# Nine dense spans instead of seven in a graph kernel's second layer, with three PSUM accumulators

**Profile.** How to read it: one execution, slowest core, us unless ns; L and a number is a source line. 1 busy time by engine, 2 the same in 40 slices (tenths; PEclk the granted TensorE clock), 3 DMA queues, 4 the chain that set the end, 5 groups by cost and what they waited for, 6 DMA issues and landing times.

```text
span 1113.1 us, 19456 instructions
## 1 busy us (share of the span) xinstructions
PE 965.8 (87%) x6859; PEld 887.5 (80%) x6859; DVE 629.2 (57%) x1873; ACT 235.9 (21%) x703; POOL 781.7 (70%) x932
## 2 busy tenths in 40 slices
PE   7999799898999998898999898789878788886886
PEld 6888577788988898897898787679777677776776
DVE  3576425765556565475675345557546655555643
ACT  4555300122212122122121121212111111110111
POOL 4534377677777777777777777746777777777774
PEclk9999855798989898899898898889899998899998
DMA  6411233333433333333333333423333333333332
GB/s 202 127 57 53 79 106 102 88 108 105 115 105 108 111 105 108 111 106 113 108 107 111 108 105 107 122 81 95 111 112 113 111 104 112 112 111 113 109 105 80
DMA packets 61670, 118.18 MB, mean 106 GB/s; under 512 B 13765, under 2 KB 37962, under 8 KB 61578
## 3 DMA queue, kind: packets, MB, share of 16 engines
q0 software_dynamic: 35232, 96.25, 30.1%
q1 hardware_dynamic: 26154, 20.44, 5.9%
q10 hardware_dynamic: 192, 0.27, 0.1%
HBM read 103.88 MB, written 13.03 MB: 105 GB/s over the span
## 4 chain that ended last, share of the span: by engine, by line
POOL 57%; issue 19%; PE 18%; DVE 3%; DMA 2%; ACT 1%; SPq 1%; ACTq 0%; DVEq 0%; POOLq 0%
POOL msgs L628 31%; POOL msgs L645 23%; PE bank L1643 3%; PE bank L1534 3%; PE bank L1526 3%; PE bank L1780 2%; PE bank L1801 2%; POOL rstd L607 1%; POOL rstd L614 1%; PE bank L1716 1%; PE bank L1791 1%; PE bank L1715 1%; PE bank L1663 0%; PE bank L1814 0%; DVE ysum L1127 0%
## 5 line engine op out<-in xcount | busy, mean ns | idle before, releaser
L628 POOL DMA_INDIRECT msgs<-msg_table,gidx x416 | 400.9, 964 | 142.3 <-issue 123.4
L645 POOL DMA_INDIRECT msgs<-g_table,got_i x318 | 307.5, 967 | 108.8 <-issue 92.8
L1643 PE MATMUL bank<-oh,msgs 128*128 128x80 f32 x1664 | 238.6, 305 | 31.0 <-DMA msgs<-msg_table,gidx 30.9
L1643 PEld LDWEIGHTS bank<-oh,msgs 128*128 128x128 f32 x1664 | 229.3, 221 | 40.2 <-DMA msgs<-msg_table,gidx 29.6
L1780 PE MATMUL bank<-oh,msgs 128*128 128x128 f32 x1272 | 172.6, 286 | 61.4 <-DMA msgs<-g_table,got_i 55.1
L1780 PEld LDWEIGHTS bank<-oh,msgs 128*128 128x128 f32 x1272 | 158.0, 198 | 74.7 <-issue 52.9
L1320 DVE TENSOR_SCALAR oh<-bank,got_s,got_w 128x128 f32<-128x128 f32 x318 | 109.1, 403 | 80.1 <-PE bank L1780 79.9
L1165 DVE TENSOR_TENSOR aggT<-aggT,bank 128x160 f32 x52 | 16.6, 319 | 156.1 <-PE bank L1643 156.1
L1314 DVE TENSOR_SCALAR shared<-bank,near_dst 128x128 f32<-128x128 f32 x175 | 60.2, 344 | 68.1 <-PE bank L1791 67.7
L1801 PE MATMUL bank<-e_mem,shared 128*128 128x128 f32 x700 | 92.3, 295 | 3.9 <-DMA shared<-g_table 3.9
L1801 PEld LDWEIGHTS bank<-e_mem,shared 128*128 128x128 f32 x700 | 90.5, 212 | 4.2 <-issue 4.1
(11 more groups left out here) (278 smaller groups left out, 1207.3 us busy)
## 6 DMA issues: line engine op xcount, KB each, us to landing
msgs<-msg_table,gidx POOLq DMA_INDIRECT x416, 2.7
msg_table<-yrow SPq DMA_DIRECT2D x50, 128.0 KB, 1.7
msgs<-g_table,got_i POOLq DMA_INDIRECT x318, 2.7
g_table<-aggT SPq DMA_DIRECT2D x25, 128.0 KB, 2.3
out_dram<-ih_raw SPq DMA_DIRECT2D x12, 256.0 KB, 2.7
xr<-in_x_dram SPq DMA_DIRECT2D x1, 1792.0 KB
xr<-in_x_dram SPq DMA_DIRECT2D x1, 896.0 KB, 5.3
shared<-g_table SPq DMA_DIRECT2D x7, 128.0 KB, 2.2
```

The lines of the kernel that those rows point to most:

```text
L628: pool.indirect_dma_start(msgs[:, b, j, :], None, msg_table, bass.IndirectOffsetOnAxis(ap=gidx[:, t:t + 1], axis=0)).then_inc(s_gathered[b ...
L645: pool.indirect_dma_start(slot_msg[:, 3 * (c % 6) + n, :], None, table, bass.IndirectOffsetOnAxis(ap=got_i[:, t:t + 1], axis=0)).then_inc( ...
L1643: last = pe.matmul(bank[b][:, k * P:k * P + width], msgs[:, b, j, k * P:(k + 1) * P], oh[:, b, j, 0:width], start=(j == 0), stop=(j == GRO ...
```

**Timings so far.**

| what | value |
|---|---|
| median of three runs | 1114.51 us |
| profiled execution, its time | 1114.97 us |
| profiled execution, its span | 1113.1 us |
| mean granted TensorE clock | 0.903 of 2.4 GHz |
| busy share of the span: TensorE, GpSimd, VectorE, ScalarE | 87%, 70%, 57%, 21% |
| chain that ended last, share of GpSimd | 57%, with a further 19% "issue" |
| chain: gathers of the first layer (L628), of the second (L645) | 31%, 23% |

**Computes.**

```python
h = jnp.maximum(_layernorm(x), 0.0)
x = x + L0(h, src, dst, edge_type_2)                      # first layer: messages, gates, MLP
h = jnp.maximum(_layernorm(x), 0.0)
msg = edge_val[:, None] * h[edge_col]                     # edge_row = src, edge_col = dst (dst is sorted)
aggr = segment_sum(msg, edge_row) + (1.0 + eps) * h
r = jnp.maximum(jnp.maximum(aggr @ W1 + b1, 0.0) @ W2 + b2, 0.0)
x = x + (r - mean(r)) * scale * rsqrt(var(r) + 1e-10) + offset
```

**Patch.**

`CAP` goes from 13 to 12 and `SPARSE` from 311 to 281 tiles, so the sparse part has 24 x 12 + 6 = 294 places instead of 318, and the dense part nine spans of 15 tiles instead of seven. The nine pieces of a block are built in three groups (4, 4, 1) instead of two (4, 3); the last one lies in the spare half of a bank. Three banks take turns as the sum, so a block's dense products may come two blocks later. The g rows of the spans are loaded in three groups, after the stores of tile 22, 23 and 24, instead of all after the last; the first block's first pieces are built and multiplied between the last node tiles' work. The gathers read the first 18 tiles of the g table instead of 19.

```diff
-CAP = 13
+CAP = 12
-SPARSE = 311
+SPARSE = 281
...
-    READY = 19
+    READY = 18
+    WINDOWS_AT = ((NT - 2, 0, 7), (NT - 1, 7, 8), (NT, 8, 9))
...
+        total = [bank[n][:, 0:D] for n in range(3)]
-        HALVES = ((0, 4), (4, ND))
+        PIECES = ((0, 4), (4, 8), (8, ND))
+        def pieces_at(v, h):
+            last = 2 if v == 0 else 5 if v < 3 else (v + 1) % 3
+            return (bank[6][:, :], bank[3][:, :], bank[last][:, D:D + P])[h]
...
                     store_g(w)
-                sp.wait_ge(s_got, 2)
-                sp.wait_ge(s_gstored, 16 * NT)
-                for n in range(ND):
-                    first = sp.value_load(...)
-                    sp.dma_start(l_window[:, n, :], g_table[bass.ds(first, P), :]).then_inc(l_win, 16)
+                    for group, (stored, a, b) in enumerate(WINDOWS_AT):
+                        if stored == w + 1:
+                            sp.wait_ge(s_got, 2)
+                            sp.wait_ge(s_gstored, 16 * stored)
+                            for n in range(a, b):
+                                first = sp.value_load(...)
+                                sp.dma_start(l_window[:, n, :], g_table[bass.ds(first, P), :]).then_inc(l_win[group], 16)
...
 # VectorE, the last two node tiles
                 chunk_one_hot(3)
+                pairs(0, 0)
                 residual(w)
...
                 chunk_one_hot(6)
+                pairs(0, 1)
                 residual(w)
+                pairs(0, 2)
+                finish_scale(w)
                 chunk_one_hot(7)
-                finish_scale(w)
                 own_part(w)
-                pairs(0, 0)
-                pairs(0, 1)
...
 # TensorE, from the last node tile on
                 chunk(3)
+                own_rows(1)
                 chunk(4)
                 turn1(w - 1)
+                build(0, 0)
                 mlp1(w)
...
-                own_rows(1)
                 chunk(5)
                 mlp3(w)
                 chunk(6)
+                pe.wait_ge(s_x2, NT)
+                build(0, 1)
+                pe.wait_ge(s_tg, NT)
+                build(0, 2)
+                chunk(7)
+                pe.wait_ge(l_adjout, 3)
+                own_rows(2)
                 turn1(w)
-                chunk(7)
+                chunk(8)
                 g_product(w)
-                for h in range(2):
-                    build(0, h)
-                chunk(8)
-                for h in range(2):
-                    build(1, h)
+                dense(0, 0, 7)
+                build(1, 0)
                 chunk(9)
-                dense(0)
+                dense(0, 7, 8)
+                build(1, 1)
+                build(1, 2)
+                chunk(10)
+                dense(1, 0, 8)
+                build(2, 0)
+                chunk(11)
+                dense(0, 8, 9)
+                dense(1, 8, 9)
+                build(2, 1)
+                build(2, 2)
...
 # TensorE, v > 3: a block's dense product after its third chunk instead of its fourth
-                            if n == 3:
+                            if n == 2:
                                 dense(v)
...
 # VectorE, the end: the rows of the last but two pair are added after all one-hots
+                add_rows(NPT - 3)
                 for p in range(NPT - 2, NPT):
```

More of the change, by code:

```diff
@@ L60, in gnn_kernel @@
     WIN = PW + 2
-    READY = 19
-    assert SPARSE + ND * SPAN == ET and NQ * 2 == NSS and SUPER == 2 * GROUP and R <= P and TO <= 512 and ND == 7
-    assert GROUP < SPAN <= 2 * GROUP and SPARSE // GROUP * GROUP == SUPER * (NSS - 1)
+    READY = 18
+    WINDOWS_AT = ((NT - 2, 0, 7), (NT - 1, 7, 8), (NT, 8, 9))
+    assert SPARSE + ND * SPAN == ET and NQ * 2 == NSS and SUPER == 2 * GROUP and R <= P and TO <= 512 and ND == 9
+    assert GROUP < SPAN <= 2 * GROUP
     ctx = ExitStack()
@@ L155, in gnn_kernel @@
         col = isr[:, 0, :]
-        ctrl = sb("ctrl", [1, NG + 8], I32)
+        ctrl = sb("ctrl", [1, NG + 12], I32)
         chk = sb("chk", [P, 8])
@@ L195, in gnn_kernel @@
         l_adj = [e_mem[:, n * ND * P:(n + 1) * ND * P].rearrange("p (s n) -> p s n", s=ND) for n in range(2)]
[L196 to L199, removed]
+        l_diag = [e_mem[:, 2 * ND * P + n * P:2 * ND * P + (n + 1) * P] for n in range(3)]
+        self_all = e_mem[:, 0:NT * 2 * NGR].rearrange("p (v s) -> p v s", v=NT)
+        assert NT * 2 * NGR <= 2 * ND * P and 2 * ND * P + 3 * P <= max(EI + EW + EF, RING)
         bst0 = sb("bst0", [P, 6])
@@ L291, in gnn_kernel @@
         s_self = sem("s_self"); s_block_of = sem("s_block_of"); s_span = sem("s_span"); s_inside = sem("s_inside")
-        l_win = sem("l_win"); l_pairs = sem("l_pairs"); l_built = sem("l_built"); l_adjout = sem("l_adjout"); l_dense = sem("l_dense")
+        l_win = [sem(f"l_win{n}") for n in range(3)]; l_pairs = sem("l_pairs"); l_built = sem("l_built"); l_adjout = sem("l_adjout"); l_dense = sem("l_dense")
         l_diagout = sem("l_diagout"); h_dst = sem("h_dst")
@@ L372, in gnn_kernel @@
         CHUNK_AT = [min(c for c in range(NCHUNK) if CHUNKS[c][0] == v) for v in range(NT)]
-        HALVES = ((0, 4), (4, ND))
+        PIECES = ((0, 4), (4, 8), (8, ND))
+        def pieces_at(v, h):
+            last = 2 if v == 0 else 5 if v < 3 else (v + 1) % 3
+            return (bank[6][:, :], bank[3][:, :], bank[last][:, D:D + P])[h]
         TILES_USED = [CHUNK_END[v] - CHUNK_AT[v] for v in range(NT)]
-        ROWS_DONE = [CHUNK_END[1] + 10] + [CHUNK_END[2 * p + 1] + 6 for p in range(1, (NT + 1) // 2 - 1)]
+        ROWS_DONE = [CHUNK_END[1] + 9] + [CHUNK_END[2 * p + 1] + 7 for p in range(1, (NT + 1) // 2 - 1)]
         IN_SLOT = [16 * sum(len(CHUNKS[m][1]) for m in range(c % 6, c + 1, 6)) for c in range(NCHUNK)]
@@ L462, in _ @@
                     store_g(w)
-                sp.wait_ge(s_got, 2)
-                sp.wait_ge(s_gstored, 16 * NT)
-                for n in range(ND):
-                    first = sp.value_load(ctrl[0:1, FLAG + 1 + n:FLAG + 2 + n], min_val=0, max_val=(NT - 1) * P)
-                    sp.dma_start(l_window[:, n, :], g_table[bass.ds(first, P), :]).then_inc(l_win, 16)
+                    for group, (stored, a, b) in enumerate(WINDOWS_AT):
[3 more added lines that the diff above has]
+                            for n in range(a, b):
+                                first = sp.value_load(ctrl[0:1, FLAG + 1 + n:FLAG + 2 + n], min_val=0, max_val=(NT - 1) * P)
+                                sp.dma_start(l_window[:, n, :], g_table[bass.ds(first, P), :]).then_inc(l_win[group], 16)
             with sp.Else():
@@ L826, in own_scale @@
                 act.wait_ge(s_own, 1)
-                act.activation(l_diag[v % 2], ident[:, :], ACT.Identity, scale=own_w[:, v:v + 1]).then_inc(l_diagout, 1)
+                act.activation(l_diag[v % 3], ident[:, :], ACT.Identity, scale=own_w[:, v:v + 1]).then_inc(l_diagout, 1)
             def relu_turned(v):
@@ L834, in relu_turned @@
                 for k in range(KD):
-                    last = act.activation(f_rT[v % 2][:, k, :], bank[v % 2][:, k * P:(k + 1) * P], ACT.Relu, bias=bias[:, 22 + k:23 + k])
+                    last = act.activation(f_rT[v % 2][:, k, :], total[v % 3][:, k * P:(k + 1) * P], ACT.Relu, bias=bias[:, 22 + k:23 + k])
                 last.then_inc(l_rT, 1)
@@ L844, in adjacency_out @@
             def adjacency_out(v, h):
-                a, b = HALVES[h]
-                act.wait_ge(l_built, 2 * v + h + 1)
-                act.copy(l_adj[v % 2][:, a:b, :].rearrange("p s n -> p (s n)"), bank[(6, 3)[h]][:, 0:(b - a) * P]).then_inc(l_adjout, 1)
+                a, b = PIECES[h]
+                act.wait_ge(l_built, 3 * v + h + 1)
+                act.copy(l_adj[v % 2][:, a:b, :].rearrange("p s n -> p (s n)"), pieces_at(v, h)).then_inc(l_adjout, 1)
             flag = flag_of(act)
@@ L869, in _ @@
                     sort_out(i, 3)
-                own_scale(0)
-                own_scale(1)
+                for v in range(3):
+                    own_scale(v)
                 for w in range(NPAIR - LAG, NT):
@@ L878, in _ @@
                     g_rows(w - 1)
+                    if w == NT - 1:
+                        adjacency_out(0, 0)
                     mlp2(w)
+                adjacency_out(0, 1)
+                adjacency_out(0, 2)
                 norm_row1(NT - 1)
@@ L882, in _ @@
                 g_rows(NT - 1)
-                for h in range(2):
-                    adjacency_out(0, h)
-                for h in range(2):
+                for h in range(3):
                     adjacency_out(1, h)
                 relu_turned(0)
-                own_scale(2)
                 relu_turned(1)
@@ L891, in _ @@
                     adjacency_out(v, 0)
-                    if v == 2:
-                        adjacency_out(v, 1)
+                    if v % 2 == 0 and v > 2:
+                        relu_rows(v // 2 - 1)
+                    adjacency_out(v, 1)
+                    adjacency_out(v, 2)
```

(118 more changed lines are left out.)

**After the run.** New time over old: 0.9778, so faster.

The kernel takes 1087.76 us (median of four runs, 1087.66 to 1088.9) against 1113.36 us before (now also four runs): 25.6 us less by the medians; the ratio of the runs is 0.9778, 95% interval 0.9759 to 0.9796. The profiled execution took 1087.69 us, its span is 1086.0 us (before 1113.1).

A forecast was written before the change was run, and what follows sets the result against it. The prediction took GpSimd's gathers to set the second layer's pace from about 770 us on. It summed 1114.5 - 30 (gathers) - 5 (slot waits) + 2 (end) = 1081 us, range 1072 to 1090.

The forecast's parts named there:

- 24 gathers at 1.255 us each, 30 us: In the second layer, running at the pace of GpSimd's gathers, removing 24 gathers at 1.255 us each saves 30 us.
- TensorE gets some 0.9 us more a block and stays below the gathers' pace: In each second-layer block, TensorE's matmuls go from 10.5 to 11.4 us, still below the gathers' 15.1 us.
- The strongest way to the other side, TensorE as the pace: In the blocks, all matmuls at half clock would take 23 us each, about 1270 us in total; chance of slower 0.02.
- 5 of the 16 us of slot waits come back at the start: At the second layer's start, earlier first dense products and a third sum bank recover 5 of 16.0 us of slot waits.
- the right danger: At the last node tiles, new pairs and builds inside their chain of waits could keep all 16 us of slot waits.
- 2 us lost at the end: At the layer's end, eight more records and a fuller TensorE cost about 2 us.

**Why the prediction was right, but for two terms.**

The prediction was 1081 us, range 1072 to 1090; the kernel took 1087.76 us. Its mechanism was right: the main cause of the 25.6 us is that GpSimd issues 24 indirect gathers fewer in a stretch that goes at their pace.

*24 gathers at 1.255 us each, 30 us.* Right. The second layer's gathers, with the gaps of their issue, took 400.3 us before and 367.4 us after, 32.9 us less: 24 at 1.26 us are 30.2 us, and the others became a little shorter (960 instead of 967 ns of busy time). Leaving out 24 more, with every matmul kept, took a further 28.8 us off (1087.8 to 1058.9 us), about 2 of them in the drain at the end.

*TensorE gets some 0.9 us more a block and stays below the gathers' pace.* This was right from 800 us on. From there to the last gather TensorE still waited 29.3 us for gathers, where it had waited 50.4 us in the kernel before. Nor did the clock fall with the fuller TensorE: the granted clock was 1.00 from 800 to 1050 us, where it had been 0.93 to 1.00 before. The strongest way to the other side, TensorE as the pace, was real in one place only. From 720 to 800 us, while it caught up on the first blocks' dense products, TensorE was busy 77.6 of 80 us.

*5 of the 16 us of slot waits come back at the start.* This step failed: in sum nothing came back. The slot waits did fall, from 16.0 to 2.4 us, but GpSimd then stood 14.62 us before the reciprocal root of the first pair of row blocks, with the gathers queued behind it, where it had stood 3.1 us before. So 2.1 us came back at the start, and a later root's wait near the end took 2.07 us again: slot and root waits together were 19.1 us before and after. The prediction named the right danger (the new work stands inside the last node tiles' chain, which could keep all 16 us) but its sum gave it no weight, and it looked for the wait at the slots only. How much of it is left hangs on when TensorE's catch-up begins, as two runs that changed one thing each show beside the full change:

| what was changed from the full change | first dense product begins | time |
|---|---|---|
| g rows of the spans loaded after the last store again | 735.57 us | 1102.15 us |
| nothing | 721.32 us | 1087.76 us |
| last node tile's root after chunk 8's gathers, not chunk 10's | 711.43 us | 1079.22 us |

14.25 us later cost 14.4 us, and 9.89 us earlier gave 8.5 us. So the early loads of the spans are worth 14.4 us inside the change, and something else in it used them up. One part is shown: chunk 7's one-hot is made behind the last node tile's scale, which waits for GpSimd's root, and that kept TensorE idle for 6.8 us with the catch-up still ahead; with that root two chunks earlier 1.2 us of it were left, and 8.5 us came back. The rest is put down to the longer catch-up with nine spans instead of seven, which no run tried by itself. Moving the first row root and VectorE's statistics for it three chunks later gave only 2.7 us: the gathers waited 5.0 us more for slots, and the root, whose statistics now came later themselves, still waited 9.26 us (18.8 us in all where it was 19.1). What the root's place in GpSimd's queue costs by itself stays open, as no run moved it alone.

*2 us lost at the end.* Too small: 5.6 us, from the start of the last gather to the end of the span. Up to the issue of the last store, where the prediction saw the loss, it was 0.8 us. Nearly all of the other 4.8 us is GpSimd's last DRAIN, an instruction at the program's end that lasted 8.25 us instead of 1.75 and that the prediction didn't look at.

The profiled spans differ by 27.1 us, where the sum had 33. So the forecast came out closer than these two terms alone, 5 and 3.6 us too favourable, would have it: the gathers gave 2.9 us more than the 30 counted, which is luck.

The Trainium skill says of this queue, in "Perfetto Trace Analysis", section "Tensor Engine Instruction (MATMUL, LD_WEIGHTS)", that GpSimd works strictly first in, first out. The trace agrees: for 14.62 us, up to 754.59 us, no gather passed the waiting root, though TensorE had freed the slot of the next three by 740.9 us.

**What to carry to other kernels.**

Where one engine's queue sets the pace, fewer entries are worth their full price (here 24 gathers some 30 us), and the price is the step from one to the next, gap included. A wait that disappears from a queue has gained nothing until the sum of all waits in that queue is smaller: ask what releases each of them, and move that. Just before a stretch in which an engine must catch up, its idle time went into the end nearly one for one; that it costs nothing in the slack that follows was not tried.

**What was not expected of the hardware.**

GpSimd's last drain isn't constant. It took 1.75 us in the kernel with 734 indirect gathers, 8.25 us in four kernels with 710 (the full change, and three that moved only an operation or a load), 7.60 us with 702 and 6.13 us with 686, and where it is long it ends the program after the last output store has landed. From 686 to 710 it grows by 0.0885 us a gather, by the two ends; why it is 1.75 us at 734 is open, and no run tried it.

In the kernel with the late loads, TensorE stood 12.91 us and then ran its next 28 dense records in 5.97 us instead of the 3.29 us of the full change, near the lower of the clock's two levels, 1.2 GHz (granted clock 0.53 from 735.0 to 741.5 us). The kernel before the change had the same in the same place, after a wait of 3.94 us for the loads (granted clock 0.56 from 728 to 734 us):

```profile
728.05 5.88 PE L1801 MATMUL bank<-e_mem,shared 128*128 128x128 f32 x28 [3.94 <-DMA shared<-g_table]
```

So a wait there cost more than its length.
